# Attention's row maxima: one reduction over two PSUM banks in place of two over one bank each

### What is the reference?

```python
xn = _layernorm(x)
scores = jnp.einsum('bhqd,bhkd->bhqk', q, k) / jnp.sqrt(jnp.asarray(hd, x.dtype))
attn = jax.nn.softmax(scores, axis=-1)
out = jnp.einsum('bhqk,bhkd->bhqd', attn, v)
out = jnp.einsum('bsd,ed->bse', out.transpose(0, 2, 1, 3).reshape(B, S, D), w_out) + b_out
```

### Which lines change?

Two maxima matmuls now fill the two banks of one slot and both increment its semaphore. VectorE waits for both and reduces the two banks in one instruction, 128 x 2 results from 128 x 2 x 512. There are two slots of two banks, where there were four of one. The four small steps that make the shift of a unit (`shift_rows`) are interleaved with the maxima of two tiles instead of one. TensorE's order over two key steps is written out in a list, and the bursts are cut at 256 and 128 columns instead of 340 and 170.

```diff
+        NPAIR = NMX // 2
...
+        mx_full, mx_free = sems("mx_full", NPAIR), sems("mx_free", NPAIR)
...
+        def max_pair(n):
+            return n // 2 % NPAIR
...
-                pe.wait_ge(mx_free[n % NMX], max_count(turn, n) + OPEN)
+                pe.wait_ge(mx_free[max_pair(n)], max_count(turn, n) + OPEN)
...
-                if third == 0:
-                    weigh(turn, j, kt, 0, 340)
-                elif third == 1:
-                    weigh(turn, j, kt, 340, 512)
-                    weigh(turn, j, kt + 1, 0, 170)
+                if part == 0:
+                    weigh(turn, j, kt, 0, 256)
+                elif part == 1:
+                    weigh(turn, j, kt, 256, 512)
+                    weigh(turn, j, kt + 1, 0, 128)
                 else:
-                    weigh(turn, j, kt + 1, 170, 512)
+                    weigh(turn, j, kt + 1, 128, 512)
...
+            order = [("score", 0), ("max", 0), ("max", 1), ("score", 1), ("weigh", 0), ("score", 2), ("max", 2), ("max", 3),
+                     ("score", 3), ("weigh", 1), ("max", 4), ("max", 5), ("score", 4), ("score", 5), ("score", 6),
+                     ("max", 6), ("max", 7), ("weigh", 2), ("score", 7)]
...
-                    for slot in range(8):
-                        u, tile = max_tile(j, kt + slot // 4)
-                        more = exists(turn, u)
-                        if more and slot % 2 == 0:
-                            max_scores(turn, u, tile, slot % 4)
-                        scores(turn, j, kt + slot // 4, slot % 4)
-                        if more and slot % 2 == 1:
-                            max_scores(turn, u, tile, slot % 4)
-                        if slot in (2, 5, 7):
-                            third = (2, 5, 7).index(slot)
...
+                    for kind, i in order:
+                        u, tile = max_tile(j, kt + i // 4)
+                        if kind == "score":
+                            scores(turn, j, kt + i // 4, i % 4)
+                        elif kind == "max":
+                            if exists(turn, u):
+                                max_scores(turn, u, tile, i % 4)
+                        elif kt > 0:
+                            burst(turn, j, kt - 2, i)
...
-                dve.wait_ge(mx_full[n % NMX], max_count(turn, n) + 1)
-                row, chunk = KT // 2 * max_head(c) + tile // 2, max_chunk(tile, c)
-                v.tensor_reduce(max_part[g_off % 3][:, row, chunk:chunk + 1], psum[:, NST + n % NMX, :], AX.X, ALU.max)\
-                    .then_inc(mx_free[n % NMX], 1)
+                dve.wait_ge(mx_full[max_pair(n)], turn * (PERIOD * 8 * KT // NMX) + 2 * (n // NMX) + 2)
+                row, chunk, bank = tile // 2, max_chunk(tile, c), NST + n % NMX
+                v.tensor_reduce(max_part[g_off % 3][:, row::KT // 2, chunk], psum[:, bank:bank + 2, :], AX.X, ALU.max)\
+                    .then_inc(mx_free[max_pair(n)], 1)
...
-                for c in range(4):
+                for c in (0, 2):
                     maxima(turn, g_off, tile, c)
-                    if tile == 0 and g_off > 0:
-                        shift_rows(turn, g_off - 1, c)
+                    if tile < 2 and g_off > 0:
+                        shift_rows(turn, g_off - 1, 2 * tile + c // 2)
```

More of the change, by code:

```diff
@@ L193, in build @@
         st_full, st_free = sems("st_full", NST), sems("st_free", NST)
-        mx_full, mx_free = sems("mx_full", NMX), sems("mx_free", NMX)
+        mx_full, mx_free = sems("mx_full", NPAIR), sems("mx_free", NPAIR)
         pv_done = sems("pv_done", NP)
@@ L644, in max_scores @@
                 mm(psum[:, NST + n % NMX, :], q_stk[buffer(u)][rows, q0:q0 + P].bitcast(F32R),
-                   k_stk[buffer(u)][rows, k0:k0 + 512].bitcast(F32R), start=True, stop=True).then_inc(mx_full[n % NMX], 1)
+                   k_stk[buffer(u)][rows, k0:k0 + 512].bitcast(F32R), start=True, stop=True).then_inc(mx_full[max_pair(n)], 1)
             def scores(turn, j, kt, c):
@@ L670, in weigh, with burst @@
                     last.then_inc(pv_done[kt % NP], 1)
-            def burst(turn, j, kt, third):
-                if third == 0:
-                    weigh(turn, j, kt, 0, 340)
-                elif third == 1:
-                    weigh(turn, j, kt, 340, 512)
-                    weigh(turn, j, kt + 1, 0, 170)
+            def burst(turn, j, kt, part):
+                if part == 0:
[3 more added lines that the diff above has]
+                    weigh(turn, j, kt + 1, 0, 128)
                 else:
-                    weigh(turn, j, kt + 1, 170, 512)
+                    weigh(turn, j, kt + 1, 128, 512)
             def merge_weights(n):
@@ L705, in unit @@
                 for kt in range(0, KT, 2):
-                    for slot in range(8):
-                        u, tile = max_tile(j, kt + slot // 4)
-                        more = exists(turn, u)
-                        if more and slot % 2 == 0:
-                            max_scores(turn, u, tile, slot % 4)
-                        scores(turn, j, kt + slot // 4, slot % 4)
-                        if more and slot % 2 == 1:
-                            max_scores(turn, u, tile, slot % 4)
-                        if slot in (2, 5, 7):
-                            third = (2, 5, 7).index(slot)
[L716 to L719, removed]
+                    for kind, i in order:
[7 more added lines that the diff above has]
+                            burst(turn, j, kt - 2, i)
+                        elif j > 0:
+                            burst(turn, j - 1, KT - 2, i)
             run_units(pe, unit)
@@ L1099, in shift_rows @@
                     end = max_number(g_off + 1, 0, 0)
-                    for n in range(end - NMX, end):
-                        dve.wait_ge(mx_free[n % NMX], max_count(turn, n) + (1 + OPEN))
+                    for n in (end - 4, end - 2):
+                        dve.wait_ge(mx_free[max_pair(n)], max_count(turn, n) + (1 + OPEN))
                     last = v.tensor_reduce(neg_max[:, :], max_part[g_off % 3][:, :, :], AX.X, ALU.max, negate=True)
```

### What does the profiler show before the change?

How to read it: one execution, slowest core, us unless ns; L and a number is a source line. 1 busy time by engine, 2 the same in 40 slices (tenths; PEclk the granted TensorE clock), 3 DMA queues, 4 the chain that set the end, 5 groups by cost and what they waited for, 6 DMA issues and landing times.

```text
span 3623.7 us, 81863 instructions
## 1 busy us (share of the span) xinstructions
PE 3435.1 (95%) x29136; PEld 1792.5 (49%) x29136; DVE 3257.0 (90%) x6288; ACT 2628.3 (73%) x4874; POOL 671.2 (19%) x384
## 2 busy tenths in 40 slices
PE   7999699999999999999999999999999995999996
PEld 4665344444444444444444444444444444878785
DVE  7888499999999999999999999999999953778785
ACT  2233158888888888888887888888888893555553
POOL 6888410000000000000000000000000002455554
PEclk9999779999999999999999999999999997999998
DMA  4444501121111121111121111112111102112110
GB/s 142 133 133 126 130 14 24 23 40 25 23 24 24 23 37 27 24 23 24 23 34 28 26 23 24 23 24 36 29 23 23 24 13 75 42 65 69 50 59 24
DMA packets 91915, 159.12 MB, mean 44 GB/s; under 512 B 18568, under 2 KB 54664, under 8 KB 85120
## 3 DMA queue, kind: packets, MB, share of 16 engines
q1 hardware_dynamic: 91520, 153.86, 19.8%
HBM read 93.01 MB, written 60.82 MB: 42 GB/s over the span
## 4 chain that ended last, share of the span: by engine, by line
PE 73%; issue 7%; POOL 6%; DVE 4%; POOLq 3%; ACT 3%; DVEq 2%; DMA 1%; ACTq 0%; SPq 0%
PE psum L666 31%; PE psum L644 21%; PE psum L653 18%; POOLq L1314 3%; PE psum L581 2%; POOL r_cos L1315 1%; POOL x_in L1323 1%; POOL parts L1319 1%; POOL r_sin L1313 1%; DVE stats L1155 1%; DVE psum L1214 1%; POOL x_dif L1302 1%; ACT xn L918 1%; ACT z L918 1%; DVEq L1245 1%
## 5 line engine op out<-in xcount | busy, mean ns | idle before, releaser
L1091 DVE TENSOR_REDUCE max_part<-psum 128x1 f32<-128x512 f32 x4096 | 2469.4, 677 | 57.7 <-PE psum L644 57.6
L864 ACT ACTIVATE probs<-psum 128x512 f32<-128x512 f32 x4096 | 2155.2, 598 | 327.7 <-PE psum L653 322.8
L644 PE MATMUL psum<-k_stk,q_stk 48*128 48x512 f32 x4096 | 1495.5, 457 | 44.6 <-DMA k_stk<-scratch_k 32.1
L653 PE MATMUL psum<-q_stk,k_stk 50*128 50x512 f32 x4096 | 1460.7, 451 | 0.0
L666 PE MATMUL psum<-probs,v_head 128*32 128x340 f32 (+3 forms) x16384 | 1211.5, 391 | 0.1
L644 PEld LDWEIGHTS psum<-k_stk,q_stk 48*128 48x128 f32 x4096 | 659.8, 187 | 579.3 <-issue 428.0
L653 PEld LDWEIGHTS psum<-q_stk,k_stk 50*128 50x128 f32 x4096 | 651.2, 185 | 434.5 <-ACT probs L864 384.7
L666 PEld LDWEIGHTS psum<-probs,v_head 128*32 128x32 f32 x16384 | 377.4, 109 | 464.7 <-issue 442.7
L1351 POOL COPY v_head<-v_all 128x512 f32 (+1 forms) x32 | 19.6, 614 | 2346.0 <-ACT o_head L792 2346.0
L792 ACT ACTIVATE parts<-r_cos 128x512 fp32r<-128x512 f32 x64 | 40.1, 627 | 262.1 <-POOL r_cos L1315 262.1
L1040 DVE SCALAR_TENSOR_TENSOR x_mix<-x_dif,mu,xn_t 128x512 f32<-128x512 f32 x64 | 105.9, 1713 | 45.3 <-POOL x_dif L1302 39.2
(11 more groups left out here) (150 smaller groups left out, 3295.3 us busy)
## 6 DMA issues: line engine op xcount, KB each, us to landing
q_stk<-scratch_q SPq DMA_DIRECT2D x192, 128.0 KB, 6.1
k_stk<-scratch_k SPq DMA_DIRECT2D x192, 128.0 KB, 7.9
scratch_q<-parts SPq DMA_DIRECT2D x32, 512.0 KB, 3.6
scratch_k<-parts SPq DMA_DIRECT2D x32, 512.0 KB, 3.8
scratch_o<-o_head SPq DMA_DIRECT2D x256, 34.0 KB
x_in<-in_x SPq DMA_DIRECT2D x16, 512.0 KB, 3.9
scratch_x<-x_in SPq DMA_DIRECT2D x16, 512.0 KB, 2.9
a_raw<-scratch_o SPq DMA_DIRECT2D x32, 256.0 KB
```

The costliest lines, as they stand in the source:

```text
L644: mm(psum[:, NST + n % NMX, :], q_stk[buffer(u)][rows, q0:q0 + P].bitcast(F32R), k_stk[buffer(u)][rows, k0:k0 + 512].bitcast(F32R), start= ...
L653: mm(psum[:, n % NST, :], k_stk[buffer(j)][rows, kt * P:(kt + 1) * P].bitcast(F32R), q_stk[buffer(j)][rows, q0:q0 + 512].bitcast(F32R), st ...
L864: nc.scalar.activation(probs[kt % NP][:, c * 512:(c + 1) * 512], psum[:, n % NST, :], ACT.Exp, scale=HD ** -0.5).then_inc(st_free[n % NST], 1)
L1091: v.tensor_reduce(max_part[g_off % 3][:, row, chunk:chunk + 1], psum[:, NST + n % NMX, :], AX.X, ALU.max)\
```

### How long did it take before?

| | |
|---|---|
| median of 3 runs | 3617.05 us |
| the profiled execution | 3625.76 us, its span 3623.7 us |
| TensorE matmuls busy | 3435.1 us (95%) |
| VectorE busy | 3257.0 us (90%) |
| ScalarE busy | 2628.3 us (73%) |
| the maxima on VectorE, L1091 | 4096, 2469.4 us busy |
| the exponentials on ScalarE, L864 | 4096, 2155.2 us busy |
| maxima matmuls, L644 | 4096, mean 457 ns |
| score matmuls, L653 | 4096, mean 451 ns |
| matmuls of probs with v, L666 | 16384, mean 391 ns |
| granted TensorE clock, mean | 0.971 |

### What was expected?

VectorE was taken as the bound before, TensorE after, at 4.68 us a period, 0.14 less: 70 us over some 501 periods plus 3 us for the 22 tiles ahead of the first unit, 3617 - 73 = 3544 us, range 3490 to 3640.

### Did it help?

New time over old: 1.0344, so slower.

The changed kernel took 3747.13 us (median of 4 runs, 3725.53 to 3757.01), the kernel before beside it 3618.57 us: a ratio of 1.0344, with an interval of 1.0315 to 1.0373. The change made it slower by about 129 us.

A forecast was written before the change was run, and what follows sets the result against it.

The forecast's parts named there:

- VectorE's saving: Maxima in attention: a two-bank instruction takes about 1.13 us, VectorE's period 4.54 us, alone giving 0.28 us a period.
- The slot for a matmul left alone: TensorE's groups of 5, 4 and 7 between bursts: one matmul ends two groups alone, adding 0.23 us a period.
- if both waits go, TensorE needs 4.82 - 0.38 = 4.44 us: TensorE's period in attention: without weight-load waits of 0.21 us for ScalarE and 0.17 for VectorE, 4.44 us remain.
- eight pairs: Score and maxima matmuls side by side on TensorE in the old groups of 6, 4 and 6, 0.23 us a pair.
- the ninth slot: TensorE's matmul groups after the change: nine slots instead of eight pairs, raising its need from 4.44 to 4.67 us a period.
- the way to a slower kernel: TensorE in attention: weight-load waits hidden under matmuls, only 0.1 us of room; period 4.92 us, 3667 us; slower by over 0.2%: 0.20.

### Why was the prediction wrong?

The forecast was 3544 us, 73 us faster; the kernel took 3747 us, outside the range of 3490 to 3640.

**The main cause.** TensorE's new order with its burst cuts, with single maxima kept, took 3742 us, as much as the whole change (3747 us). With it the plain period of two key steps is 4.90 us, where VectorE had held it at 4.78 us. The order puts three score matmuls together, with three score banks; a later score then waits for the third of their exponentials, and the burst parts and the next scores stand behind it in TensorE's queue. This loop was shown in a variant of the order that has groups of 6, 4 and 6 matmuls between burst parts and single maxima: its period of 4.89 us fell to 4.61 us with the exponentials cut to 384 of 512 columns. In the changed kernel, with groups of 5, 4 and 7, a second limit lies just under the loop: TensorE's own groups and bursts take 4.84 us. So by an estimate from these numbers only about half of the 0.12 us would go if the loop alone went; no run parts the two there. No run parts the order from the cuts either, but the burst parts add up to less than before, 2.14 us a period in place of 2.21.

**The old order was no way out.** The two-bank maxima with TensorE's order and cuts as before took 3849 us: that order puts a burst part inside one of the four pairs, so the pair's slot is full late and free late.

**VectorE's saving: right.** The prediction said that a two-bank maximum would take 1.13 us against two at 0.602. Where VectorE sets the pace it took 1.13 us. The saving is worth nothing once another limit lies above 4.78 us a period: with single maxima and the same order a unit took 40.05 us, with pairs 39.93.

**The slot for a matmul left alone: its size was right.** A maxima and a score matmul run side by side, and an odd group leaves one alone, which was put at 0.23 us a period. Groups of five and seven take 0.90 and 1.14 us, where groups of six took 0.89. But in a kernel with single maxima and the new order, making the groups even left the period at 4.89 us: there the loop holds it, with or without the slot.

**The step that failed: "if both waits go, TensorE needs 4.82 - 0.38 = 4.44 us".** The 0.38 us were two waits of TensorE's weight loads, 0.21 us for ScalarE and 0.17 for VectorE, taken off the period of 4.82 us. Two things were wrong. First, these waits were partly hidden under matmuls in flight and could not simply be taken off: where nothing made TensorE wait it took 4.62 us with eight pairs, not 4.44. With the ninth slot that alone puts it at 4.85 us, above the old 4.82, and 4.84 us is what the changed kernel's chain has. The groups and bursts of the chain of waits, added up, would have said so. Second, the wait for ScalarE was assumed to go. Nothing in the change makes an exponential shorter, and the order decides how scores queue up for their banks; that loop was not followed at all. The prediction named the first flaw as the way to a slower kernel, with 4.92 us a period and 3667 us. The period came out near that, at 4.90 us, which was partly luck: the loop with ScalarE adds to it and was no part of that way. The time did not, for two more terms.

**Left out: the start of a unit.** The first two periods of each unit stand 0.81 us above the plain ones (0.06 before). TensorE now reaches the first burst part with one score fewer ahead of it, and stands there for ScalarE's copy of the last unit's output: 44.2 us in 63 waits, none before. Moving only that copy one exponential forward made the unit 0.56 us shorter.

**Left out: the clock.** 160 us of the attention ran at half clock, against 65 before. Of the 122.8 us between the spans, 83 are 64 units x 1.29 us at full clock, and nearly all of the other 40 are in the units that hold these stretches.

**Left out, on the good side: the shift steps.** On a VectorE that was the bound they cost 0.38 us a unit before, and nothing after.

The sum of a unit at full clock: 0.96 for the plain periods, 0.75 for its start, less 0.38, is 1.33 us; measured were 1.29.

### What carries over to other kernels?

An engine that is never idle is the bound, but the next limit may be 3% behind it. Before pricing a shorter instruction, add up the other engine's own chain through one period, not its listed waits, and follow each buffer ring once around: who frees the bank that this instruction needs, and what stands in order between. Reordering an in-order queue to feed one engine in pairs moves every other consumer's spacing. With three score banks, three scores together turned ScalarE's slack of 0.5 us a period into a wait of TensorE.

### What did the runs show of the hardware?

Where the loop over the units turns, TensorE stands for some 2.8 us (in one turn looked at 2.83 before, 2.70 after), and in this gap or right behind it the granted clock falls to half. The changed kernel's chain of waits there:

```profile
1521.20 0.43 PE psum L657
1521.63 2.70 issue
1524.33 0.79 PE psum L657
1525.12 0.43 PE psum L648 x2
```

The clock was 1.00 up to 1523.0 us, inside the gap, and 0.50 from there. The score that took 0.43 us takes 0.79 after the gap. How long it stays low differs. Attention also begins with such a stretch. Rows of windows, of the kernel before and then after (window, its length, busy us and count of PE, PEld, DVE, ACT, POOL, then the granted clock, DMA share, GB/s):

```profile
465.00:520.00 55.00, 53.30 (x276) 26.11 (x278) 49.01 (x87) 24.34 (x46) 6.67 (x5) 0.72 0.01 2
1935.00:1955.00 20.00, 18.25 (x112) 7.42 (x114) 11.40 (x19) 10.29 (x20) 0.00 (x0) 0.57 0.03 9
```

```profile
465.00:580.00 115.00, 106.88 (x614) 45.98 (x617) 80.53 (x77) 54.40 (x103) 6.49 (x5) 0.61 0.01 3
2010.00:2060.00 50.00, 46.92 (x300) 19.24 (x295) 29.43 (x26) 26.20 (x51) 0.00 (x0) 0.59 0.02 5
```

At half clock for twice (1 - clock) of each window: 31 and 17 us before, 90 and 41 us after, although TensorE's matmuls fill 91 to 97% of these windows. Of the ten kernels run beside the one before, three have groups of 5, 4 and 7 matmuls between burst parts: the changed one, the new order with single maxima, and the changed one with the copy of the output moved forward. They had 116 to 249 us of low clock in attention, and the runs of each lay 31 to 48 us apart. All others, with groups of 6, 4 and 6 or 4, 4 and 8, had 51 to 72 us and runs at most 16 us apart. With single maxima in the new order, moving one maxima matmul behind the burst part, which makes 5, 4 and 7 into 6, 4 and 6, brought 3742 to 3693 us, though the unit at full clock fell by only 0.3 us (19 us in all); the low clock fell from 116 to 55 us. Why a stretch lasts longer with these groups stays open.

The Trainium skill, TensorE: Matmul & The Clock Gate, "Part 1: The HAM clock gate", says that the throttled state is the default and that activity releases it, with levels of 1.2 and 2.4 GHz. The trace agrees: the clock falls in or behind a gap of 2.7 to 2.8 us. The measurement decides on how long it then stays low: with TensorE busy nearly all the time it stayed at the lower level for 82 us without a break at the start of attention, and for 92 us behind a loop turn in the kernel with the copy moved forward.
